# Four graph layers on one core: part of a gathered tile is fetched by SyncE and copied by VectorE instead

## The chip, the cores and the metric

One core of a Trainium2 chip runs the whole program in one launch. The metric is the device time in microseconds (us), from the start of the program to its end on that core. The kernel before took 8120.1 us (median of three runs, 8118.17 to 8121.1).

## The reference

Four message-passing layers over one graph of 12,500 nodes with 96 features, all float32. The 212,500 edges are padded to 416 groups of 512. Each layer gathers the rows of the edges' source nodes, forms a message per edge, sums the messages by destination, runs two 96 x 96 products per node, and ends in a layer norm. The layer that is changed has index 2; its message is the gathered row itself:

```python
pooled = jax.ops.segment_sum(feature[src], dst, num_segments=n_nodes)
pooled = pooled + (1.0 + eps[0]) * feature
h = jax.nn.relu(pooled @ W1 + b1) @ W2 + b2
...
h = (h - mean) * jax.lax.rsqrt(var + BN_EPS) * gamma + beta
return jax.nn.relu(h)
```

Layer 0 adds an edge term to the gathered row before a relu, layer 1 multiplies the gathered row by one, and layer 3 passes source and destination rows through a small network for each edge.

## The kernel before

**Tiles and groups.** Edges are sorted by destination and come in 416 groups of 512, a group being 4 tiles of 128 edges. 16 groups make a lap (`LAP`), and a layer has 26 laps. GpSimd gathers a tile by one indirect transfer (`gather`, L521 to L527): 128 rows of 96 numbers from a table in HBM into one of 8 slots of `gat`. Groups 0 to 14 of a lap are gathered so, 60 tiles. Group 15 is not gathered: the node features also lie in SBUF with nodes as columns (`nodes_a`, `nodes_b`), and ScalarE copies 320 of the group's 512 columns one at a time (L862), VectorE the other 192 (L1026), into `cols`. TensorE turns these into rows (`rows_of_columns`, L649) and ScalarE writes them to the ninth slot of `gat` (`write_rows`, L879).

**One step of layer 2.** For each group VectorE builds a one-hot matrix `hot` (L1033), TensorE waits for the group's gather and multiplies (four matmuls, L597), and VectorE adds the sum to a window of 64 nodes (L1051), which raises `window_added`. Each engine runs the same 16 steps per lap in a loop written out by hand (`laps`). Behind the add VectorE makes its 12 column copies, three quads of four, for the step that lies three ahead (`AHEAD`); a quad's node numbers come from `src_list` by one register load (L1014). ScalarE makes 20 copies, five quads, at each step.

**What waits for what.** GpSimd gathers into a slot once the group eight before has been added. SyncE's queue is in program order. In layer 2 it does this per lap: it loads the gather indices of one half-lap (L376) when the group that last used that half is added (group 15 for one half, group 7 for the other), and the two pieces of `src_list` (L387) when the copies that read them are done. ScalarE's `write_rows` stands at step 13 of a lap, behind TensorE's `rows_of_columns` at its own step 13, which needs all 512 columns; ScalarE's copies for the next lap come behind it. Once in a lap each engine also does one chunk of 500 nodes of the layer's two products (`mlp_chunk`: L620 and L629 on TensorE, L829 and L834 on ScalarE, L1109 on VectorE).

Of the kernel before, what the change touches and what calls it, by code (L numbers as in the profile page):

```python
# [32 lines left out]
ACT_QUADS = 80  # L33
AHEAD = 3


# [85 lines left out]


def column(place):

    return place % J * P + place // J


def build(nc, a, n_nodes, n_groups):
# [10 lines left out]
    with ExitStack() as ctx:  # L140
# [16 lines left out]
        cols = sb("cols", [D + 1, GE])  # L157
        src_list = sb("src_list", [1, GE], I32)
        attr = sb("attr", [P, SLOTS, GE])
        idx = sb("idx", [P, LAP, J], I32)  # L160
# [89 lines left out]
        cols_used = sem("cols_used")  # L250
        rows_made = sem("rows_made")
        row_loaded = [sem(f"row_loaded{q}") for q in range(ROWSLOTS)]

# [97 lines left out]
        def lap_value(g, l, per=1, plus=1):  # L351

            return g.uses(LAP).value(per, per * (l * LAPS + plus))

        def gathered_value(g, l):

            if g.slot(SLOTS) == SLOTS - 1:
                return lap_value(g, l, 16 * J)
            return slot_value(g, l, 16 * J)
# [8 lines left out]
        def _(sp):  # L368
# [10 lines left out]
            def load_list(l, g, h):  # L379
# [4 lines left out]
                for first, last in [(0, ACT_QUADS), (ACT_QUADS, QUADS)]:  # L384
# [3 lines left out]
                                 a["src_cols"][rows, bass.ds(group, J)].unsqueeze(0)).then_inc(list_loaded[h], 16)  # L388

            def load_attributes(l, g, early=False):  # L390
# [21 lines left out]
            for g in range(SLOTS):  # L412
                load_attributes(0, Step(g), True)

            sp.wait_ge(prep_done, 1)
# [32 lines left out]
            for l in range(4):  # L448
                with sp.If(general == 0):

                    sp_lag = SLOTS + 3
                    for g, c, stage in laps(sp, NCH, LAP, sp_lag):
                        early = l == 0 and g.i is None and g.const < SLOTS
                        if l and g.i is None and g.const == 0:
                            load_indices(l, g)
                        if g.slot(SLOTS) == SLOTS - 2 and g.back(-2).within(G):
                            load_indices(l, g.back(-2))
                        if g.slot(SLOTS) == 0 and g.within(G):
                            load_list(l, g, g.slot(LAP) // SLOTS)
# [12 lines left out]
                with sp.Else():  # L472
                    if l == 0:
# [28 lines left out]
        def _(pool):  # L502
# [17 lines left out]

            def gather(table, to, indices, done):  # L521

                for j in range(J):
                    pool.indirect_dma_start(  # L524
                        out=gat[:, to, j * D:(j + 1) * D], out_offset=None, in_=table,
                        in_offset=bass.IndirectOffsetOnAxis(ap=idx[:, indices, j:j + 1], axis=0),
                    ).then_inc(done, 16)  # L527

            def gather_group(l, table, g, early=False):
# [9 lines left out]
                pool.nop(nofuse=True)  # L539
                gather(table, q, g.slot(LAP), gathered[q])  # L540

# [44 lines left out]
        def _(pe):  # L586
# [80 lines left out]
            for l in range(4):  # L667
                lag = [1, 1, 0, 3][l]
                with pe.If(general == 0):
                    for s, c, stage in laps(pe, NCH, LAP, lag):  # L670
# [34 lines left out]
                        if g.within(G):  # L705
                            if l == 2:
                                q = gat_slot(g, l)
                                if copied(g, l):
                                    pe.wait_ge(rows_made, lap_value(g, l))
                                else:  # L710
                                    pe.wait_ge(gathered[q], gathered_value(g, l))
                                window_sums(l, g, gat[:, q, :])
                            else:
                                pe.wait_ge(msg_ready, g.value(1, n_attr[l] * G + 1))
                                window_sums(l, g, msg[:, g.slot(2), :])
                        if l == 1 and s.within(G):
# [3 lines left out]
                            else:  # L720
                                pe.wait_ge(gathered[s.slot(SLOTS)], gathered_value(s, l))
                            pe.wait_ge(window_added, s.value(1, l * G + SLOTS - 1))
                            pe.matmul(ps[s.slot(2)][:, WIN:WIN + J * D], ident[:, :], gat[:, gat_slot(s, l), :],  # L723
# [77 lines left out]
        def _(act):  # L801
# [65 lines left out]
            def write_rows(l, g):  # L867

                if l == 3:
# [10 lines left out]
                               ACT.Gelu if l == 1 else ACT.Identity).then_inc(rows_made, 1)  # L880

            for l in range(4):
                if l == 0:
# [10 lines left out]
                with act.If(general == 0):  # L894
                    for g in range(AHEAD):
                        copy_columns(l, Step(g))
                    for g, c, stage in laps(act, NCH, LAP, [1, 1, 1, 2][l]):
# [8 lines left out]
                        if g.within(G) and g.slot(LAP) == LAP - AHEAD:  # L906
                            write_rows(l, g)
                        if g.back(-AHEAD).within(G):
                            copy_columns(l, g.back(-AHEAD))
# [42 lines left out]
        def _(dve):  # L952
# [16 lines left out]
            dve.memset(hid[D:D + 1, :, :], 1.0)  # L969
            dve.memset(cols[D:D + 1, :], 1.0)  # L970
            link(dve.memset(AGG[0][:, NP:NP + WIN], 0.0))
            dve.wait_ge(bounds_spread, 1)
# [25 lines left out]
            for primed, by in [(window_added, SLOTS), (pre_ready, SLOTS), (slow_done, 1), (u_ready, PRIME),  # L998
                               (n_ready, PRIME), (r_ready, PRIME), (tx_ready, PRIME), (xc_ready, PRIME),
                               (tab_ready, PRIME), (cols_used, 1), (act_copied, 2), (dve_copied, 2)]:  # L1000
                dve.sem_inc(primed, by)
# [4 lines left out]
            def copy_columns(l, g):  # L1006
# [6 lines left out]
                def node_numbers(quad):  # L1013
# [4 lines left out]
                    return nodes  # L1018


                mine = edges_copied(position, LAP, ACT_QUADS, QUADS)
# [138 lines left out]
            for l in range(4):  # L1160
# [8 lines left out]
                with dve.If(general == 0):  # L1169
                    for s in range(AHEAD):  # L1170
                        copy_columns(l, Step(s))
                    for s, c, stage in laps(dve, NCH, LAP, lag):
                        if s.within(G):
# [5 lines left out]
                            elif l == 0:  # L1179
                                dve.wait_ge(gathered[to], gathered_value(s, l))  # L1180
                            if l == 0:
                                dve.wait_ge(attr_product, s.value(1, 1))
# [147 lines left out]
```

## Time and profile before

| what | value |
|---|---|
| time, median of 3 runs | 8120.1 us |
| time of the profiled execution | 8111.04 us |
| span in its profile | 8109.2 us |
| GpSimd's gathers, each layer | 1560, mean 945 to 948 ns |
| layer 2, first to last gather's start | 4056.9 to 6004.8 us |
| TensorE's granted clock in layer 2 | 0.50 |

The span is the part of the execution that the profiler's instructions cover; the profiled execution itself took 1.8 us more. Busy time counts what an engine executes, so a transfer that GpSimd or SyncE issues counts on GpSimd only. "Issue" is time in which an engine waited for nothing that the profile shows.

### The profile page before, as it was taken

How to read it: one execution, taken by the hardware profiler on the slowest of the kernel's cores; microseconds unless marked ns; L12 is line 12 of the kernel's file. 1: busy time of each engine (PE TensorE's matmuls, PEld its weight loads, DVE VectorE, ACT ScalarE, POOL GpSimd, SP SyncE). 2: the span in 40 equal slices, each digit the busy share in tenths (PEclk: the TensorE clock that was granted, in tenths of full speed). 3: DMA queues.
4: the chain of work that ended last, by engine and by line, in shares of the span. 5: the costliest groups of instructions: out<-in, count | busy, mean ns of one | idle time of the engine just before them, and what ended most of it. 6: DMA issues, size and time to landing. Idle time of an engine off the chain costs nothing. (4 is left out here: it accounts for less than half of the span.)

```text
span 8109.2 us, 225676 instructions
## 1 busy us (share of the span) xinstructions
PE 5554.3 (68%) x27150; PEld 4167.9 (51%) x27150; DVE 4550.5 (56%) x26678; ACT 4874.2 (60%) x34797; POOL 5968.3 (74%) x6357
## 2 busy tenths in 40 slices
PE   6878888888666766777734434433457888888888
PEld 6767667676444434444423333333345666666665
DVE  5555555555556556556544444444456666666666
ACT  5666666665555665565555555555556666666666
POOL 7777777776677777777677777777756777777775
PEclk9999999999975555555555555555568999989999
DMA  3222222222333333333222222222224555555554
GB/s 88 56 55 55 56 55 56 56 55 46 82 86 87 84 87 86 85 86 86 72 41 42 41 41 42 41 41 41 41 54 124 123 123 123 124 122 124 124 124 106
DMA packets 540566, 621.09 MB, mean 77 GB/s; under 512 B 249597, under 2 KB 425341, under 8 KB 538877
## 3 DMA queue, kind: packets, MB, share of 16 engines
q0 software_dynamic: 199680, 307.11, 19.3%
q1 hardware_dynamic: 339285, 296.64, 13.0%
q14 instruction: 1460, 11.96, 0.5%
q10 hardware_dynamic: 112, 4.92, 0.3%
q8 instruction: 29, 0.48, 0.0%
HBM read 583.46 MB, written 24.58 MB: 75 GB/s over the span
## 5 line engine op out<-in xcount | busy, mean ns | idle before, releaser
L862 ACT ACTIVATE cols<-nodes_b 96x1 f32 x16640 | 1994.5, 194 | 1004.2 <-issue 949.6
L862 ACT ACTIVATE cols<-nodes_a 96x1 f32 x16640 | 1993.2, 194 | 987.5 <-issue 984.4
L597 PEld LDWEIGHTS ps<-hot,msg 128*96 128x96 f32 x9984 | 1481.8, 238 | 1226.8 <-DVE msg L1188 629.5
L597 PE MATMUL ps<-hot,msg 128*96 128x64 f32 x9984 | 1604.1, 329 | 553.4 <-ACT msg L901 278.0
L524 POOL DMA_INDIRECT gat<-tab_x,idx x1560 | 1473.7, 945 | 504.4 <-issue 474.9
L524 POOL DMA_INDIRECT gat<-tab_a,idx x1560 | 1478.3, 948 | 485.0 <-issue 460.2
L524 POOL DMA_INDIRECT gat<-in_x,idx x1560 | 1476.1, 946 | 485.8 <-issue 473.7
L524 POOL DMA_INDIRECT gat<-tab_h,idx x1560 | 1475.3, 946 | 485.7 <-issue 461.5
L1026 DVE COPY cols<-nodes_b 96x1 f32 x9984 | 1202.2, 150 | 940.6 <-issue 939.6
L1026 DVE COPY cols<-nodes_a 96x1 f32 x9984 | 1202.8, 150 | 740.9 <-issue 738.3
L597 PE MATMUL ps<-hot,gat 128*96 128x64 f32 x3328 | 633.0, 373 | 1174.0 <-DMA gat<-tab_x,idx 914.3
L597 PEld LDWEIGHTS ps<-hot,gat 128*96 128x96 f32 x3328 | 561.7, 275 | 1314.1 <-issue 1067.7
L1033 DVE TENSOR_TENSOR hot<-ps,rel 128x256 f32<-128x256 f32 x1664 | 705.9, 424 | 324.5 <-issue 323.9
L604 PE MATMUL ps<-w,attr 33*128 33x96 f32 x3328 | 840.3, 431 | 15.9 <-DMA attr<-in_attr0T 15.9
L604 PEld LDWEIGHTS ps<-w,attr 33*128 33x128 f32 x3328 | 740.1, 325 | 132.3 <-issue 72.8
L723 PE MATMUL ps<-gat,ident 128*128 128x384 f32 x832 | 651.3, 885 | 163.0 <-DMA gat<-tab_h,idx 162.6
L1051 DVE TENSOR_TENSOR nodes_a<-nodes_a,ps 96x64 f32 x832 | 177.4, 213 | 621.7 <-PE ps L597 594.0
L689 PE MATMUL pre<-hotT,bwin 64*96 64x256 f32 x1664 | 301.5, 441 | 287.7 <-DVE hotT L1195 256.4
L604 PE MATMUL ps<-w,hid 97*128 97x96 f32 x3328 | 475.1, 291 | 0.0
L604 PEld LDWEIGHTS ps<-w,hid 97*128 97x128 f32 x3328 | 453.8, 211 | 2.6
L904 ACT ACTIVATE hid<-pre,w 96x512 f32<-96x512 f32 x416 | 280.8, 675 | 252.5 <-PE pre L695 145.3
L1188 DVE TENSOR_TENSOR msg<-ps,attr 128x384 f32<-128x384 f32 x416 | 230.6, 554 | 353.5 <-PE ps L723 351.2
(136 smaller groups left out, 4472.5 us busy)
## 6 DMA issues: line engine op xcount, KB each, us to landing
attr<-in_attr SPq DMA_DIRECT2D x832, 192.0 KB
drow<-in_dst_rows SPq DMA_DIRECT2D x832, 64.0 KB
attr<-in_attr0T SPq DMA_DIRECT2D x416, 64.0 KB
gat<-in_x,idx POOLq DMA_INDIRECT x1560
gat<-tab_h,idx POOLq DMA_INDIRECT x1560
gat<-tab_x,idx POOLq DMA_INDIRECT x1560
gat<-tab_a,idx POOLq DMA_INDIRECT x1560
bwin<-tab_b SPq DMA_DIRECT2D x832, 24.0 KB
```

The source lines that it names most:

```text
L524: pool.indirect_dma_start(out=gat[:, to, j * D:(j + 1) * D], out_offset=None, in_=table, in_offset=bass.IndirectOffsetOnAxis(ap=idx[:, ind ...
L597: mm = pe.matmul(ps[b][0:D, 0:WIN], lhs[:, j * D:(j + 1) * D], hot[:, g.slot(4), j * WIN:(j + 1) * WIN], start=(j == 0), stop=(j == J - 1))
L604: mm = pe.matmul(ps[bank][:, j * D:(j + 1) * D], lhs[:, j * P:(j + 1) * P], weights, start=True, stop=True)
L689: pe.matmul(pre[0:D, h, 0:GE // 2], bwin[half, rs, :], hotT[half, b, :], start=True, stop=False)
L723: pe.matmul(ps[s.slot(2)][:, WIN:WIN + J * D], ident[:, :], gat[:, gat_slot(s, l), :], start=True, stop=True).then_inc(rows_passed, 1)
L862: ins = act.activation(cols[0:D, column(place):column(place) + 1], XT[l][:, bass.ds(node, 1)], ACT.Identity)
L904: act.activation(hid[0:D, b, :].rearrange("d (h e) -> d h e", h=2), pre[0:D, :, 0:GE // 2], ACT.Relu, bias=wt("bm1")).then_inc(hid_ready, 1)
L1026: ins = dve.tensor_copy(cols[0:D, column(place):column(place) + 1], XT[l][:, bass.ds(node, 1)])
L1033: dve.tensor_tensor(hot[:, g.slot(4), :].rearrange("p (j w) -> p j w", j=J), ps[NUMBERS][:, 0:WIN].unsqueeze(1).to_broadcast([P, J, WIN]), ...
L1051: dve.tensor_tensor(window, window, ps[g.slot(2)][0:D, 0:WIN], ALU.add).then_inc(window_added, 1)
L1188: dve.tensor_tensor(msg[:, b, :], ps[b][:, WIN:WIN + J * D], attr[:, q, 0:J * D], ALU.mult).then_inc(msg_ready, 1)
```

## The change

In layer 2, GpSimd leaves out the fourth tile of group 14 in every lap (`SHORT_LAYERS`, `SHORT_GROUP`), so that it gathers 59 tiles a lap. The tile's first 64 rows are fetched by SyncE, one transfer of one row each, into the buffer `fetched_rows` (`fetch_rows`, with the quads spread over 14 of SyncE's steps by `rows_fetched`). For the other 64 VectorE copies the nodes' columns into `half_cols`, four at each step, with a register load of its own. TensorE turns `half_cols` into rows with one more matmul in `rows_of_columns`. ScalarE puts both halves into the slot of group 14 (`place_tile`, behind `write_rows`) and raises `tile_placed`, for which TensorE waits before group 14. SyncE loads the node numbers: 64 for itself once a lap, 32 for VectorE twice a lap. The diff, cut to its core:

```diff
+SHORT_LAYERS = (2,)
+SHORT_GROUP = 14
+HALF = P // 2
+FETCH_STEPS = 14
+FETCH_LAG = 6
...
+def rows_fetched(position):
...
+    quads = HALF // QUAD
+    mine = range(quads * position // FETCH_STEPS, quads * (position + 1) // FETCH_STEPS)
+    return [range(QUAD * q, QUAD * (q + 1)) for q in mine]
...
+            def load_half_list(at, group, loaded):
+                sp.dma_start(half_list[:, at].rearrange("a (p j) -> a p j", j=1),
+                             a["src_cols"][at, bass.ds(group, 1)].unsqueeze(0), allow_slow_non_contiguous=True
+                             ).then_inc(loaded, 16)
+            def load_copy_list(l, g, h):
+                sp.wait_ge(dve_copied, g.uses(LAP).value(2, 2 * l * LAPS + h + 1))
+                at = slice(HALF + h * (HALF // 2), HALF + (h + 1) * (HALF // 2))
+                load_half_list(at, g.uses(LAP).value(LAP * J, SHORT_GROUP * J + J - 1), copy_listed[h])
+            def fetch_rows(l, g):
+                position = g.slot(LAP)
+                if position == 0:
...
+                    sp.wait_ge(tile_placed, short_value(g, l))
...
+                    sp.wait_ge(fetch_listed, short_value(g, l, 16))
...
+                for quad in rows_fetched(position):
+                    _, nodes = nc.values_load_multi_w_load_instructions(
+                        half_list[0:1, quad.start:quad.stop], engines=(mybir.EngineType.SP,),
...
+                    for row, node in zip(quad, nodes):
+                        sp.dma_start(fetched_rows[row:row + 1, :], table[bass.ds(node, 1), :]
+                                     ).then_inc(row_fetched, 16)
+                if position == FETCH_STEPS:
...
+                        load_half_list(slice(0, HALF), group if last else g.uses(LAP).value(LAP * J, LAP * J + group),
+                                       fetch_listed)
...
                         if g.slot(SLOTS) == 0 and g.within(G):
                             load_list(l, g, g.slot(LAP) // SLOTS)
+                            if l in SHORT_LAYERS:
+                                load_copy_list(l, g, g.slot(LAP) // SLOTS)
...
+                        if l in SHORT_LAYERS and g.back(FETCH_LAG).within(G):
+                            fetch_rows(l, g.back(FETCH_LAG))
...
-                gather(table, q, g.slot(LAP), gathered[q])
+                gather(table, q, g.slot(LAP), gathered[q], J - 1 if short(g, l) else J)
...
             def rows_of_columns(l, g):
                 wait_copied(l, g)
                 weights, rows = (wt("Wpre", D + 1), D + 1) if l == 1 else (ident[0:D, 0:D], D)
+                if l in SHORT_LAYERS:
+
+                    pe.wait_ge(tile_placed, short_value(g, l))
+                    pe.matmul(ps[ROWS[l]][:, J * D:(J + 1) * D], half_cols[0:rows, :], weights, start=True, stop=True
+                              ).then_inc(half_product, 1)
...
+                                if short(g, l):
+                                    pe.wait_ge(tile_placed, short_value(g, l, plus=2))
                                 window_sums(l, g, gat[:, q, :])
...
+            def place_tile(l, g):
+
+                to = gat[:, SHORT_GROUP % SLOTS, (J - 1) * D:J * D]
+                act.wait_ge(window_added, g.uses(LAP).value(LAP, l * G + SHORT_GROUP + 1))
+                act.wait_ge(half_product, short_value(g, l))
+                act.activation(to[HALF:P, :], ps[ROWS[l]][HALF:P, J * D:(J + 1) * D],
+                               ACT.Gelu if l == 1 else ACT.Identity)
+                act.wait_ge(row_fetched, short_value(g, l, 16 * HALF))
+                act.activation(to[0:HALF, :], fetched_rows[:, :], ACT.Identity).then_inc(tile_placed, 1)
...
+                if l in SHORT_LAYERS:
+                    if position % SLOTS == 0:
+                        dve.wait_ge(copy_listed[position // SLOTS], short_value(g, l, 16))
+                        dve.nop(nofuse=True)
+                    quad = slice(HALF + QUAD * position, HALF + QUAD * (position + 1))
+                    _, nodes = nc.values_load_multi_w_load_instructions(
+                        half_list[0:1, quad], engines=(mybir.EngineType.DVE,),
...
+                    for k, node in enumerate(nodes):
+                        at = quad.start + k
+                        dve.tensor_copy(half_cols[0:D, at:at + 1], XT[l][:, bass.ds(node, 1)])
```

**SyncE, the loop of layer 2.** One pass from the wait for group 15 on. Before:

```order
L375 REGISTER_ALU
L376 ISA [waits window_added]
L376 DMA idx<-in_src_cols 128x32
L381 REGISTER_ALU
L387 ISA [waits dve_copied,act_copied]
L387 DMA src_list<-in_src_cols 1x40x4
L387 ISA
L387 DMA src_list<-in_src_cols 1x24x4
```

The same place in the change:

```order
L416 REGISTER_ALU
L417 ISA [waits window_added]
L417 DMA idx<-in_src_cols 128x32
L448 REGISTER_ALU
L450 REGISTER_ALU [waits tile_placed]
L454 TENSOR_LOAD half_list [waits fetch_listed]
L459 ISA
L459 DMA fetched_rows<-tab_x 1x96
L459 ISA
L459 DMA fetched_rows<-tab_x 1x96
L459 ISA
L459 DMA fetched_rows<-tab_x 1x96
```

The lists for the copying engines (L428, and L432 for VectorE's new one) now stand behind two quads of rows, and the next wait for a group's add stands behind nine. Between the wait for group 7 and the end of the lap's fetches lie the other seven quads.

**VectorE, one step of layer 2.** From the add of a window to the second list's load. Before:

```order
L1049 REGISTER_ALU [waits seg_done]
L1051 ISA [waits window_added]
L1051 TENSOR_TENSOR nodes_a<-nodes_a,ps 96x64
L1014 TENSOR_LOAD src_list x2
L1026 ISA
L1026 COPY cols<-nodes_b 96x1
```

In the change:

```order
L1170 REGISTER_ALU [waits seg_done]
L1172 ISA [waits window_added]
L1172 TENSOR_TENSOR nodes_a<-nodes_a,ps 96x64
L1134 TENSOR_LOAD half_list
L1140 ISA
L1140 COPY half_cols<-nodes_b 96x1
L1140 ISA
L1140 COPY half_cols<-nodes_b 96x1
L1140 ISA
L1140 COPY half_cols<-nodes_b 96x1
L1140 ISA
```

One load and four copies stand ahead of the three quads that were there, at every step, and nothing else of the step has moved.

**ScalarE, step 13 of a lap.** What follows the write of group 15's rows. Before:

```order
L878 ISA [waits cols_used]
L879 ACTIVATE gat<-ps 128x384 [waits window_added]
L847 REGISTER_ALU [waits cols_used]
L850 TENSOR_LOAD src_list [waits list_loaded0]
L850 TENSOR_LOAD src_list
```

In the change:

```order
L980 REGISTER_ALU [waits window_added]
L981 ACTIVATE gat<-ps 64x96 [waits half_product]
L983 ISA
L984 ACTIVATE gat<-fetched_rows 64x96 [waits row_fetched]
L941 REGISTER_ALU [waits cols_used]
L944 TENSOR_LOAD src_list [waits list_loaded0]
L944 TENSOR_LOAD src_list
```

The next lap's column copies on ScalarE now stand behind a wait for the 64 fetched rows.

## Rows read from the trace of the kernel before

**Rows 1.** The page, busy time of each engine over the whole span.
```profile
span 8109.2 us, 225676 instructions
PE 5554.3 (68%) x27150; PEld 4167.9 (51%) x27150; DVE 4550.5 (56%) x26678; ACT 4874.2 (60%) x34797; POOL 5968.3 (74%) x6357
```

**Rows 2.** Busy time in one stretch of layer 2: us, engines, clock, DMA share, GB/s.
```profile
4800.00:5200.00 400.00, 160.11 (x761) 130.26 (x759) 179.79 (x1201) 214.07 (x1717) 302.17 (x321) 0.50 0.21 41
```

**Rows 3.** The gathers of layer 2 (L524): duration min/median/max in ns, first and last start.
```profile
L524 POOL DMA_INDIRECT gat<-tab_x,idx x1560: 940/944/1985, 4056.9 to 6004.8; - x195
```

**Rows 4.** GpSimd in order of time, the end of layer 2.
```profile
start us, us, engine line op out<-in xcount [idle before <-releaser]
6003.60 0.95 POOL L524 DMA_INDIRECT gat<-tab_x,idx  x1 [0.30 <-issue]
6004.85 0.94 POOL L524 DMA_INDIRECT gat<-tab_x,idx  x1 [0.30 <-issue]
```

**Rows 5.** VectorE's groups of instructions from 4400 to 5600 us.
```profile
L1026 DVE COPY cols<-nodes_b 96x1 f32 x3072 | 371.1, 150 | 278.6 <-issue 278.6
L1051 DVE TENSOR_TENSOR nodes_a<-nodes_a,ps 96x64 f32 x257 | 55.4, 216 | 324.3 <-PE ps L597 318.4 <-issue 6.0
```

**Rows 6.** VectorE in order of time, in one lap of layer 2.
```profile
5000.67 0.22 DVE L1051 TENSOR_TENSOR nodes_a<-nodes_a,ps 96x64 f32 x1 [1.99 <-PE ps L597]
5001.53 0.49 DVE L1026 COPY cols<-nodes_b 96x1 f32 x4 [0.65 <-issue]
5002.37 0.95 DVE L1026 COPY cols<-nodes_b 96x1 f32 x8 [0.34 <-issue]
5003.30 0.42 DVE L1033 TENSOR_TENSOR hot<-ps,rel 128x256 f32<-128x256 f32 x1
...
5044.87 0.42 DVE L1033 TENSOR_TENSOR hot<-ps,rel 128x256 f32<-128x256 f32 x1 [3.34 <-issue]
```

**Rows 7.** ScalarE's groups of instructions from 4400 to 5600 us.
```profile
L862 ACT ACTIVATE cols<-nodes_b 96x1 f32 x5132 | 617.0, 194 | 383.9 <-issue 382.4
L829 ACT ACTIVATE buf_b<-pre,w 96x500 f32<-96x500 f32 x16 | 10.8, 672 | 94.7 <-PE pre L620 94.7
L834 ACT ACTIVATE nodes_a<-pre,w 96x500 f32 x16 | 10.8, 672 | 6.9 <-PE pre L629 6.9
L879 ACT ACTIVATE gat<-ps 128x384 f32<-128x384 f32 x16 | 7.8, 490 | 68.4 <-PE ps L653 68.4
```

**Rows 8.** ScalarE in order of time, step 13 of the lap of rows 6.
```profile
5027.17 0.49 ACT L879 ACTIVATE gat<-ps 128x384 f32<-128x384 f32 x1 [4.25 <-PE ps L653]
```

**Rows 9.** SyncE's queue in order of time, the same lap.
```profile
5001.06 0.34 SPq L376 DMA_DIRECT2D idx<-in_src_cols  x1
5001.72 1.70 SPq L387 DMA_DIRECT2D src_list<-in_src_cols  x2
5039.37 0.34 SPq L376 DMA_DIRECT2D idx<-in_src_cols  x1
5075.90 0.34 SPq L376 DMA_DIRECT2D idx<-in_src_cols  x1
```

**Rows 10.** What SyncE's queue waited for, 4400 to 5600 us: total, times, longest.
```profile
SPq L376 <- DVE nodes_a L1051: 1111.1, 32, 35.8
```

**Rows 11.** Issue times of SyncE's transfers by line, ns min/median/max, whole span.
```profile
L387 SPq DMA_DIRECT2D src_list<-in_src_cols x416: 690/758/3888, 31.1 to 8027.7; - x139
L425 SPq DMA_DIRECT2D drow<-in_dst_rows x832: 377/479/912, 6113.4 to 8073.2; - x167
L430 SPq DMA_DIRECT2D bwin<-tab_b x832: 362/511/1178, 6115.9 to 8075.1; - x167
```

**Rows 12.** SyncE's queue in order of time, one step of layer 3.
```profile
6900.25 1.16 SPq L425 DMA_DIRECT2D drow<-in_dst_rows  x2
6902.25 1.11 SPq L430 DMA_DIRECT2D bwin<-tab_b  x2
```

**Rows 13.** TensorE in order of time, groups 14 and 15 of the lap of rows 6.
```profile
5033.90 2.82 PE L597 MATMUL ps<-hot,gat 128*96 128x64 f32 x16 [3.59 <-DMA gat<-tab_x,idx]
```

**Rows 14.** The page, DMA issues: KB each, median us from issue to landing.
```profile
tab_b<-drow SPq DMA_DIRECT2D x25, 192.0 KB, 2.0
```

More of the change, by code:

```diff
@@ L121, in edges_copied @@
     return [range(QUAD * q, QUAD * (q + 1)) for q in mine]
+def rows_fetched(position):
+    if position >= FETCH_STEPS:
+        return []
+    quads = HALF // QUAD
+    mine = range(quads * position // FETCH_STEPS, quads * (position + 1) // FETCH_STEPS)
+    return [range(QUAD * q, QUAD * (q + 1)) for q in mine]
 def column(place):
@@ L158, in build @@
         src_list = sb("src_list", [1, GE], I32)
+        half_list = sb("half_list", [1, P], I32)
+        fetched_rows = sb("fetched_rows", [HALF, D])
+        half_cols = sb("half_cols", [D + 1, P])
         attr = sb("attr", [P, SLOTS, GE])
@@ L251, in build @@
         rows_made = sem("rows_made")
+        fetch_listed = sem("fetch_listed")
+        copy_listed = [sem(f"copy_listed{h}") for h in range(2)]
+        row_fetched = sem("row_fetched")
+        half_product = sem("half_product")
+        tile_placed = sem("tile_placed")
         row_loaded = [sem(f"row_loaded{q}") for q in range(ROWSLOTS)]
@@ L353, in lap_value, with short, short_laps, short_value @@
             return g.uses(LAP).value(per, per * (l * LAPS + plus))
+        def short(g, l):
+            return l in SHORT_LAYERS and g.slot(LAP) == SHORT_GROUP
+        def short_laps(l):
+            return LAPS * sum(k < l for k in SHORT_LAYERS)
+        def short_value(g, l, per=1, plus=1):
+            return g.uses(LAP).value(per, per * (short_laps(l) + plus))
         def gathered_value(g, l):
+            if g.slot(SLOTS) == SHORT_GROUP % SLOTS:
+                tiles = 2 * J - (l in SHORT_LAYERS)
+                first = sum(LAPS * (2 * J - (k in SHORT_LAYERS)) for k in range(l))
+                return g.uses(LAP).value(16 * tiles, 16 * (first + (tiles if g.slot(LAP) == SHORT_GROUP else J)))
             if g.slot(SLOTS) == SLOTS - 1:
@@ L388, in load_list @@
                                  a["src_cols"][rows, bass.ds(group, J)].unsqueeze(0)).then_inc(list_loaded[h], 16)
+            def load_half_list(at, group, loaded):
[9 more added lines that the diff above has]
+                if position == 0:
+                    if l and g.i is None and g.const == 0:
+                        sp.wait_ge(stored[0], stored_all(l - 1, 0))
+                        sp.wait_ge(stored[1], stored_all(l - 1, 1))
+                    sp.wait_ge(tile_placed, short_value(g, l))
+                    sp.nop(nofuse=True)
+                    sp.wait_ge(fetch_listed, short_value(g, l, 16))
+                    sp.nop(nofuse=True)
+                table = [a["x"], tab_h1, tab_x2][l]
+                for quad in rows_fetched(position):
+                    _, nodes = nc.values_load_multi_w_load_instructions(
+                        half_list[0:1, quad.start:quad.stop], engines=(mybir.EngineType.SP,),
+                        min_val=0, max_val=NP - 1,
+                        skip_runtime_bounds_check_because="src holds node numbers, as the row gathers take them")
+                    for row, node in zip(quad, nodes):
+                        sp.dma_start(fetched_rows[row:row + 1, :], table[bass.ds(node, 1), :]
+                                     ).then_inc(row_fetched, 16)
+                if position == FETCH_STEPS:
+                    last = g.i is None and g.const // LAP == LAPS - 1
+                    group = SHORT_GROUP * J + J - 1
+                    if not (last and l == SHORT_LAYERS[-1]):
+                        load_half_list(slice(0, HALF), group if last else g.uses(LAP).value(LAP * J, LAP * J + group),
+                                       fetch_listed)
             def load_attributes(l, g, early=False):
@@ L413, in _ @@
                 load_attributes(0, Step(g), True)
+            load_half_list(slice(0, HALF), SHORT_GROUP * J + J - 1, fetch_listed)
             sp.wait_ge(prep_done, 1)
@@ L519, in _, with gather @@
                                channel_multiplier=1).then_inc(pool_consts, 1)
-            def gather(table, to, indices, done):
-                for j in range(J):
+            def gather(table, to, indices, done, tiles=J):
+                for j in range(tiles):
                     pool.indirect_dma_start(
@@ L721, in _ @@
                                 pe.wait_ge(gathered[s.slot(SLOTS)], gathered_value(s, l))
+                            if short(s, l):
+                                pe.wait_ge(tile_placed, short_value(s, l, plus=2))
                             pe.wait_ge(window_added, s.value(1, l * G + SLOTS - 1))
@@ L907, in _ @@
                             write_rows(l, g)
+                        if l in SHORT_LAYERS and g.within(G) and g.slot(LAP) == LAP - AHEAD:
+                            place_tile(l, g)
                         if g.back(-AHEAD).within(G):
@@ L970, in _ @@
             dve.memset(cols[D:D + 1, :], 1.0)
+            dve.memset(half_cols[:, :], 1.0)
             link(dve.memset(AGG[0][:, NP:NP + WIN], 0.0))
@@ L999, in _ @@
                                (n_ready, PRIME), (r_ready, PRIME), (tx_ready, PRIME), (xc_ready, PRIME),
-                               (tab_ready, PRIME), (cols_used, 1), (act_copied, 2), (dve_copied, 2)]:
+                               (tab_ready, PRIME), (cols_used, 1), (act_copied, 2), (dve_copied, 2),
+                               (tile_placed, 1)]:
                 dve.sem_inc(primed, by)
@@ L1018, in node_numbers @@
                     return nodes
+                if l in SHORT_LAYERS:
[5 more added lines that the diff above has]
+                        half_list[0:1, quad], engines=(mybir.EngineType.DVE,),
+                        min_val=0, max_val=NP - 1,
+                        skip_runtime_bounds_check_because="src holds node numbers, as the row gathers take them")
+                    for k, node in enumerate(nodes):
+                        at = quad.start + k
+                        dve.tensor_copy(half_cols[0:D, at:at + 1], XT[l][:, bass.ds(node, 1)])
                 mine = edges_copied(position, LAP, ACT_QUADS, QUADS)
@@ L1180, in _ @@
                                 dve.wait_ge(gathered[to], gathered_value(s, l))
+                            if l == 0 and short(s, l):
+                                dve.wait_ge(tile_placed, short_value(s, l, plus=2))
                             if l == 0:
```

## Prediction

> **What bounds the kernel now.** I read the page first. No engine is busy for the whole span; GpSimd leads with 74% [rows 1], a share that its issue time understates. So I went to layer 2 alone. There GpSimd is busy 302 of 400 us, TensorE 160 at half clock, VectorE 180 and ScalarE 214 [rows 2]. The gathers of layer 2 start over 6004.8 - 4056.9 = 1947.9 us, and 1559 steps between 1560 gathers make 1.2495 us each [rows 3]. Two gathers in order of time show the same 1.25 us, 0.94 busy and 0.30 of issue, and the second is the last of the layer [rows 4]. If the mean over the layer equals the step of two neighbours, GpSimd never waits for a free slot. It sets the layer's length, and a lap takes 60 x 1.2495 = 75.0 us. The reader is to see that all others wait for it: VectorE for TensorE 318.4 us in 1200 [rows 5], and TensorE for a gather [rows 13].
>
> **What the change removes.** 26 gathers at 1.2495 us: 32.5 us, all of it on the path while GpSimd stays the slowest. A lap becomes 59 x 1.2495 = 73.7 us. The other terms decide whether VectorE, ScalarE and SyncE can each do a lap in that time.
>
> **VectorE.** A stretch of 1200 us holds 16 laps of 75.0. The wait for TensorE is 318.4 / 16 = 19.9 us a lap [rows 5], so VectorE needs 55.1 us; loop edges such as the 3.34 us ahead of one `hot` [rows 6] are inside it. A new quad has four copies, 0.49 us, and a load. In the stream a load costs the 0.34 us between quads; the first two behind the add cost 0.65 together [rows 6]. So a quad costs 0.83 us, and at most 0.49 + 0.65 = 1.14 if the new load stands alone for all of the 0.65. I take 0.83, as the three quads that are there come out so (0.65 + 0.49 + 0.34 + 0.95 = 2.43 us). 16 x 0.83 = 13.3 us a lap makes 68.4, at the upper bound 73.3; both are below 73.7. Its cover is the wait for TensorE. If that were gone, it would cost 0.83 us a group.
>
> **ScalarE.** It waits for TensorE 94.7 + 6.9 + 68.4 = 170.0 us in 16 laps, 10.6 a lap [rows 7]. New are two activations of 64 x 96; that of 128 x 384 takes 0.49 us, so I take 0.49 as the upper bound of each. From the slack 1.3 us go with the shorter lap and 1.0 with these; 8.3 are left for a wait for the rows. Behind that wait stand all column copies of the next lap, for which TensorE's step 13 waits.
>
> **SyncE, the term that decides.** Its queue waits 1111.1 of 1200 us [rows 10], so it has room; the question is the price of one row, issue to issue, with its address. No transfer of one row is in the trace. The nearest: two `bwin` transfers, also addressed by a register, take 1.11 us, less one of 0.51 makes 0.60; two `drow` 1.16 - 0.48 = 0.68; two `src_list`, which also go to a single partition, but in 40 and 24 pieces, 1.70 - 0.76 = 0.94 [rows 9, 11, 12]. Below, the least `bwin`, 0.36. I take 0.60, for the row address; 0.36 and 0.94 are the bounds. A register load on SyncE lies between the end of `drow` at 6901.41 and `bwin` at 6902.25: 0.84 us [rows 12]. Lists cost 0.94 each, the indices 5001.72 - 5001.06 = 0.66.
>
> The time table of a lap, by the old trace: group 7 is added at 5001.06, group 15 at 5039.37, the next group 7 at 5075.90 [rows 9]. After group 7 SyncE issues 0.66 of indices, two lists and the new one (2.8), 7 loads (5.9) and 28 rows (16.8): 26.2 us. A landing takes some 2.0 us [rows 14] and ScalarE's second half 0.5, so the tile is there at 5001.06 + 28.7 = 5029.8. ScalarE comes to the wait at 5027.17 + 0.49 + 0.49 = 5028.2 [rows 8] and stands 1.6 us, less than its 8.3. TensorE wants the tile at 5033.90 - 1.25 = 5032.65 [rows 13]: 2.9 us to spare. After group 15 come 3.5 us of indices and lists, 9 loads (7.6) and 36 rows (21.6), 32.7 us, against 36.5 until the next group 7. The whole cycle, if SyncE never waited, is 64 rows (38.4), 16 loads (13.4), 7.0 of indices and lists, 2.0 of landing, 0.5 of ScalarE, and 5.5 from TensorE's group 14 to the add of 15 (5033.90 to 5039.37): **66.8 us** against 73.7. The new 64-number list falls into the wait for group 15. So the whole gain stays up to a row price of (73.7 - 28.4) / 64 = 0.71 us, and none is left at (75.0 - 28.4) / 64 = 0.73.
>
> **Small terms.** One more matmul a lap on TensorE, which is busy 40% of the layer: nothing. The 26 x 64 transfers of 384 bytes go to DMA engines that are busy 21% [rows 2]: nothing. TensorE's wait for `tile_placed` at group 14: hidden by 2.9 us; up to some 25 us late it would still cost nothing, since GpSimd needs that slot only eight groups later (five gathered groups of 5.0 us at the least). The tail of the layer: in the last lap SyncE has no index loads to wait for, so the tile is early. The end of the layer moves up by the 32.5 us.
>
> **Sum.** The profiled execution took 8111.0 us, and 8111.0 - 32.5 = 8078.5. The median of the runs shown lies 9.1 us above it, so the forecast is 8120.1 - 32.5 = **8087.6 us, 0.40% less**. 0.2% (16 us) is about what a measurement of this kernel can tell from no change.
>
> **The rivals.**
> - *SyncE becomes the bound (slower).* If a transfer to one partition has its price by the destination, as `src_list` has, a row costs 0.94 us and the cycle 28.4 + 60.2 = 88.6 us. SyncE comes late to the wait for group 7, the tile comes late, group 15 is late, and the next fetch starts late. 13.6 us a lap over 26 laps, less some 25 us of slots that GpSimd has in hand once, make +329 us: 8449. It decides from 0.73 us a row on. For it: the destination. Against it: `src_list` is cut into many pieces, one row is not, and two of three neighbours are below 0.71. 15%; the near half of it (0.73 to 0.75 us) costs at most 10 us or so.
> - *VectorE becomes the bound (slower).* Beyond (75.0 - 55.1) / 16 = 1.24 us a quad. At twice my price, 1.66, a lap is 81.7 us: 6.7 x 26 - 25 = +149, 8269. Against it: no row gives more than 1.14. 7%.
> - *The gain is given back.* The row price comes out between 0.71 and 0.75, or the quad near 1.2, so that a lap stays at about 75 us: 8120. 10%.
> - *The gathers get longer (slower).* The 3072 copies in 16 laps already run beside gathers, and the gathers have a median of 944 ns with a least of 940 [rows 3, 5], so copies do not lengthen them. If each new copy did hold up GpSimd for its 0.15 us, 64 of them would make 9.6 us a lap, less 1.25: +217 us, 8337. 2%. The Trainium skill (SBUF — State Buffer, Who interferes with whom) has such a rule: a copy of VectorE in a two-port mode holds a port pair that GpSimd needs, and the one that comes second blocks fully. By that rule the time would be the 8337; the trace does not agree so far.
> - *The forecast.* GpSimd stays the bound: 66%.
>
> **Range and chances.** The likeliest case alone spans 8078 to 8098: the whole gain, 9 us for the difference between profile and median, or a third of the gain lost to a late start of a lap. With the case of no gain that is 76%; the low end of the slow cases, up to 8130, brings it to 8 in 10. Low end 8078, high end 8130. Faster: 66% and a little of the third case, 0.68. Same: 0.10. Slower: 0.22.
>
> **What would show it.** Right: the gathers of layer 2 number 1534 at a step of 1.25 us throughout, the starts span 1915 us; `fetched_rows` transfers stand 0.60 us apart; VectorE's wait for TensorE falls to some 5 us a lap; SyncE still waits for window adds. Wrong: gaps ahead of the gathers put down to a window add, SyncE's queue without waits, rows over 0.73 us apart, or TensorE waiting for ScalarE ahead of group 14 for longer each lap.

## The result, and the profile after

The changed kernel takes 8188.7 us (median of six runs, 8184.1 to 8194.6), the kernel before 8122.4 (six runs, 8118.2 to 8125.5): a ratio of 1.0080, 95% interval 1.0069 to 1.0091. It is 66 us slower where 32 us less was forecast, and outside the range of 8078 to 8130. Its profiled execution took 8186.5 us, with a span of 8184.8.

First, where along the span the time lies: the gathers of the changed kernel by layer, with minimum, median and maximum duration in ns, then first and last start.

```profile
L609 POOL DMA_INDIRECT gat<-in_x,idx x1560: 943/947/2642, 3.5 to 1967.9; - x195
L609 POOL DMA_INDIRECT gat<-tab_h,idx x1560: 943/947/1459, 2081.2 to 4035.5; - x195
L609 POOL DMA_INDIRECT gat<-tab_a,idx x1560: 942/947/1463, 6088.1 to 8135.0; - x195
L609 POOL DMA_INDIRECT gat<-tab_x,idx x1534: 943/947/1985, 4062.9 to 5982.5; - x192
```

The layer that was changed gained: `tab_x` spans 1919.6 us, against 1947.9 [rows 3]. The layer behind it, in which no instruction was changed, lost: `tab_a` spans 2046.9 us. The row of the kernel before that answers to it:

```profile
L524 POOL DMA_INDIRECT gat<-tab_a,idx x1560: 940/944/1398, 6112.4 to 8065.0; - x195
```

That was 1952.6 us. The 75.6 us between the two spans are +6.0 up to the first gather of layer 2, -28.3 in layer 2, -2.0 between the layers, +94.3 in layer 3 and +5.6 behind its last gather. The reader is to see that the forecast's layer came out nearly as forecast, and that the loss stands where nobody was looking.

**Layer 2.** Busy time in the stretch of rows 2, then GpSimd at the layer's end, SyncE's queue over the 36 rows behind group 15's add, what that queue waited for from 4400 to 5600 us, and groups of VectorE and ScalarE from the same 1200 us.

```profile
4800.00:5200.00 400.00, 163.85 (x770) 132.77 (x771) 223.27 (x1575) 221.19 (x1774) 302.36 (x321) 0.50 0.20 42
```
```profile
5981.23 0.94 POOL L609 DMA_INDIRECT gat<-tab_x,idx  x1 [0.30 <-issue]
5982.48 0.95 POOL L609 DMA_INDIRECT gat<-tab_x,idx  x1 [0.30 <-issue]
```
```profile
5034.39 3.76 SPq L459 DMA_DIRECT2D fetched_rows<-tab_x  x8
5038.46 1.78 SPq L428 DMA_DIRECT2D src_list<-in_src_cols  x2
5040.43 0.55 SPq L432 DMA_DIRECT2D half_list<-in_src_cols  x1
5041.92 15.55 SPq L459 DMA_DIRECT2D fetched_rows<-tab_x  x28
```
```profile
SPq L417 <- DVE nodes_a L1172: 472.0, 33, 18.7
```
```profile
L1140 DVE COPY half_cols<-nodes_b 96x1 f32 x1042 | 129.2, 150 | 117.4 <-issue 88.4 <-PE ps L743 29.0
L1172 DVE TENSOR_TENSOR nodes_a<-nodes_a,ps 96x64 f32 x260 | 55.4, 213 | 93.3 <-PE ps L682 79.1 <-issue 12.0
L984 ACT ACTIVATE gat<-fetched_rows 64x96 f32<-64x96 f32 x16 | 4.5, 283 | 0.2
```

GpSimd is as busy as in rows 2, with the same 0.30 us between gathers. VectorE's quads cost (129.2 + 88.4) / 1042 x 4 = 0.84 us. ScalarE's copy of the fetched rows waits 0.2 us in 16 laps, so they are always there. SyncE needs less than I gave it. The first quad of the 28 rows, by line, from its first to its last issue:

```profile
L459 SPq DMA_DIRECT2D fetched_rows<-tab_x x4: 225/228/268, 5041.9 to 5043.2; - x4
```

Three steps in 1.3 us make 0.43 us a row. The 15.55 us of the 28 rows are six quads with a load between each two, then three steps and one issue of 0.22: (15.55 - 1.3 - 0.22) / 6 = 2.34 us a quad, and 2.34 - 4 x 0.43 = 0.62 for the load. Its queue still waits 472 of 1200 us, where it waited 1111 [rows 10].

**Layer 3.** SyncE's queue at the end of a lap of the changed kernel, and at the end of one before: issue of the last transfer of a lap, and of the first of the next.

```profile
7077.02 0.36 SPq L526 DMA_DIRECT2D out_x<-nrm  x1
7080.62 0.36 SPq L478 DMA_DIRECT2D attr<-in_attr  x1
```
```profile
7060.09 0.37 SPq L445 DMA_DIRECT2D out_x<-nrm  x1
7061.28 0.34 SPq L399 DMA_DIRECT2D attr<-in_attr  x1
```

The same step takes 3.60 us and took 1.19. The chain of waits of the changed kernel shows what lies in it: the queue waits for nothing that the profile has, between two instructions of the loop's own line.

```profile
7077.51 0.06 SPq L109
7077.57 2.77 issue
7080.33 0.06 SPq L109
```

The instructions of that line from 6300 to 7900 us say it for every lap. The columns are count, duration in ns, first and last start; the first row is the branch back, the second the first instruction behind it. Changed kernel, then before:

```profile
L109 SPq COMPARE_BRANCH  x20: 50/55/63, 6350.3 to 7881.6; - x20
L109 SPq FUSED_REGOPS  x20: 56/56/56, 6353.4 to 7884.7; - x20
```
```profile
L100 SPq COMPARE_BRANCH  x21: 45/45/50, 6377.0 to 7892.9; - x21
L100 SPq FUSED_REGOPS  x21: 60/60/60, 6377.3 to 7893.2; - x21
```

3.1 us from branch to next instruction, against 0.3. Below I call this the stall, and give it as the time from the end of the branch to the next instruction, which lies some 0.05 us under the difference of starts; its mean is 2.95 us in the changed kernel (2.75 to 3.19) and 0.25 before, over the 22 times that layer 3's loop turns back. 22 x (2.95 - 0.25) = 59 us, of the 94. How the other 35 come about stays open; they go with what waits for the late queue. (A loop of two laps stands ahead of this one. It turns back once and stalls in both kernels, by 2.45 and 2.54 us, so it adds nothing to the difference.) Waits in layer 3, from 6300 to 8000 us, of the changed kernel and of before:

```profile
DVE hotT L1318 <- DMA bwin<-tab_b: 86.9, 66, 2.8
PE pre L779 <- DVE hotT L1318: 255.1, 171, 5.8
POOL gat L609 <- PE pre L785: 73.7, 63, 4.0
```
```profile
DVE hotT L1195 <- DMA bwin<-tab_b: 20.2, 34, 1.5
PE pre L689 <- DVE hotT L1195: 218.9, 174, 5.8
```

SyncE brings `bwin` late, VectorE makes `hotT` late, TensorE waits for that, and GpSimd, which before never stood more than 0.3 us behind TensorE, now waits for it up to 4.0 us at a time. TensorE's mean granted clock from 6300 to 7900 us, most of it at the 2.4 GHz level in both, is 0.89 after and was 0.92.

### The profile page after: what moved, and what is told of

Same layout as the page of the kernel before. It is cut to its first block and busy times, and to the rows that moved or that the text cites. A ratio compares the mean times of both kernels' runs of the same rounds, so it can differ in the third digit from the quotient of the medians.

```text
span 8184.8 us, 235595 instructions
## 1 busy us (share of the span) xinstructions
PE 5639.9 (69%) x27202; PEld 4224.8 (52%) x27202; DVE 4754.9 (58%) x28343; ACT 4886.8 (60%) x34849; POOL 5960.4 (73%) x6331
## 5 line engine op out<-in xcount | busy, mean ns | idle before, releaser
L682 PEld LDWEIGHTS ps<-hot,msg 128*96 128x96 f32 x9984 | 1499.0, 240 | 1243.2 <-DVE msg L1311 627.7
L609 POOL DMA_INDIRECT gat<-tab_x,idx x1534 | 1452.9, 947 | 494.1 <-issue 457.9
L689 PE MATMUL ps<-w,hid 97*128 97x96 f32 x3328 | 495.0, 299 | 0.0
L689 PEld LDWEIGHTS ps<-w,hid 97*128 97x128 f32 x3328 | 473.7, 219 | 2.9
L680 PE MATMUL ps<-iota,ident 128*96 128x448 f32 x832 | 434.2, 607 | 0.0
```

The source lines that it names most:

```text
L609: pool.indirect_dma_start(out=gat[:, to, j * D:(j + 1) * D], out_offset=None, in_=table, in_offset=bass.IndirectOffsetOnAxis(ap=idx[:, ind ...
L680: pe.matmul(ps[b][0:D, WIN:CB], ident[:, 0:D], iota[:, WIN:CB], start=True, stop=True)
L682: mm = pe.matmul(ps[b][0:D, 0:WIN], lhs[:, j * D:(j + 1) * D], hot[:, g.slot(4), j * WIN:(j + 1) * WIN], start=(j == 0), stop=(j == J - 1))
L689: mm = pe.matmul(ps[bank][:, j * D:(j + 1) * D], lhs[:, j * P:(j + 1) * P], weights, start=True, stop=True)
```

## The experiments

Kernels were timed beside the kernel before on the same chip; a ratio is against that. A "pad" is a number of semaphore instructions in a branch of SyncE's layer 2 code that is never taken. It executes nothing and moves the loop of layer 3 to a later place in SyncE's instruction stream.

**Theory:** the loop stalls because of where it lies. The change puts code of its own ahead of it; the loop itself has 348 instructions in both kernels. **Rivals:** the new buffers moved the others in SBUF; or the change left layer 3 some state or traffic. Places below are counted in SyncE's program from its start, a transfer with a register address as two (the trace shows a MOVE ahead of each): the loop starts at 1017 before and at 1675 in the changed kernel.

### The changed kernel with a pad of 366 (loop at 2041)

```diff
                 with sp.Else():
+                    if l == 2:
+                        for _ in range(366):
+                            sp.sem_inc(slow_off, 1)
```

> The changed kernel, with 366 semaphore increments put into a branch of SyncE's program that is never executed, ahead of layer 3. They only move the code of SyncE's layer 3 loop. Position theory: the 2.95 us stall at SyncE's loop edge in layer 3 comes from where the loop's code lies, and goes; layer 3 is back at 1953 us and the time is 8122 - 28 = 8094 us. Layout theory (the new buffers moved the others in SBUF) and aftermath theory (layer 2's fetches leave layer 3 slower): 8189 us, stall as before.

8072.4 us against 8106.0, ratio 0.9956 (0.9940 to 0.9973). The stall is 0.23 us. Its line and its gathers of layers 3 and 2:

```profile
L109 SPq COMPARE_BRANCH  x21: 45/45/50, 6337.5 to 7859.7; - x21
L109 SPq FUSED_REGOPS  x21: 60/60/60, 6337.8 to 7860.0; - x21
...
L612 POOL DMA_INDIRECT gat<-tab_a,idx x1560: 940/944/1357, 6075.8 to 8028.9; - x195
L612 POOL DMA_INDIRECT gat<-tab_x,idx x1534: 940/944/2024, 4054.7 to 5970.4; - x192
```

Layer 3 spans 1953.1 us again, layer 2 1915.7. So the change without its side effect does what was forecast. The gathers' median is 944 ns with the changed kernel's buffers, so the 947 of the changed kernel's first profile is not the change's doing.

### The kernel before with a pad of 658 (loop at 1675)

```diff
                 with sp.Else():
+                    if l == 2:
+                        for _ in range(658):
+                            sp.sem_inc(slow_off, 1)
```

> The kernel before, with 658 semaphore increments in a branch of SyncE's program that is never executed, so that its layer 3 loop lies where that of the changed kernel lies. Position theory: the stall of about 2.95 us appears at each edge of SyncE's loop in layer 3, and the time becomes 8122 + 94 = 8216 us. Layout and aftermath theories: 8122 us, edge 0.25 us.

8212.6 us against 8106.0, ratio 1.0129 (1.0112 to 1.0145).

```profile
L100 SPq COMPARE_BRANCH  x19: 50/58/63, 6374.3 to 7828.2; - x19
L100 SPq FUSED_REGOPS  x19: 56/56/56, 6377.4 to 7831.2; - x19
...
L527 POOL DMA_INDIRECT gat<-tab_a,idx x1560: 938/944/1461, 6110.9 to 8164.3; - x195
```

The stall is there, 2.95 us, 22 times, and layer 3 spans 2053.4 us, in a kernel that holds nothing of the change. That is 100.8 us more than without the pad, somewhat above the 94.3 of the changed kernel. Both directions are shown: another place takes the loss away, and the place alone brings it.

### The new buffers behind all others

```diff
-        half_list = sb("half_list", [1, P], I32)
-        fetched_rows = sb("fetched_rows", [HALF, D])
-        half_cols = sb("half_cols", [D + 1, P])
...
         w = sb("w", [P, WCOLS])
+        half_list = sb("half_list", [1, P], I32)
+        fetched_rows = sb("fetched_rows", [HALF, D])
+        half_cols = sb("half_cols", [D + 1, P])
```

> The changed kernel, with its three new buffers allocated behind all others, so that the others lie in SBUF as before. Layout theory: 8094 us. Position and aftermath theories: layer 3 stays at 2047 us; if the 3 ns that each gather has become longer come from the layout, 8189 - 19 = 8170 us, else 8189.

8165.8 us, ratio 1.0076 (1.0059 to 1.0093), stall 2.87 us, layer 3 2034.8 us. The rival of the buffers falls. (Layer 3 is 12 us shorter here than in the changed kernel's first profile; no run says why.)

### The changed kernel with the change switched off

```diff
-SHORT_LAYERS = (2,)
+SHORT_LAYERS = ()
```

> The changed kernel with no short layer: all 60 tiles are gathered in layer 2, no row fetched, no column copied; the buffers, semaphores and one list load stay. SyncE's layer 3 loop lies one instruction from its place in the kernel before. Position and aftermath theories: 8122 us, or up to 19 more if the 3 ns a gather come with the buffers. Layout theory: 8122 + 94 = 8216 us.

8104.9 us, ratio 0.9999 (0.9989 to 1.0008), stall 0.24 us with the loop at 1018. The buffers and semaphores alone cost nothing.

### Which places stall: pads of 100 and of 183

The edits are those of the first pad, with 100 (loop at 1775) and 183 (loop at 1858). The question is how fine the grid is in which the place counts.

> The changed kernel with 100 increments in the branch that is never executed. The loop of 348 instructions starts at place 1775 of SyncE's program. Three theories that fit the eight loops seen so far. Coarse steps (the loop stalls when it touches more than 3 stretches of 128 instructions, counted from a fixed offset) and page theory (more than 2 pages of 256): no stall at the edge, 0.25 us. Fine steps (more than 22 stretches of 16, or 11 of 32): stall of about 2.9 us.

> The same with 183, the loop starts at place 1858. Coarse steps of 128 and fine steps: stall of about 2.9 us at the edge, time as the changed kernel's. Page theory (at most 2 pages of 256): no stall, time 33 us below the kernel before.

One execution each, beside 8115.1 us for the kernel before: 8086.7 us without a stall (0.25 us, layer 3 1954.9), and 8164.8 with one of 2.97 us (layer 3 2033.8). More executions of the pad of 100 stand below. The line of the second:

```profile
L109 SPq COMPARE_BRANCH  x20: 50/58/63, 6340.1 to 7856.3; - x20
L109 SPq FUSED_REGOPS  x20: 60/60/60, 6342.9 to 7859.2; - x20
```

At 1858 the loop stalls, where the theory of pages of 256 instructions expected none. At 1775 it does not, where the theories of steps of 16 or 32 expected a stall. The coarse steps of the expectations gave both right: a loop stalls when it touches more than three stretches of 128 instructions. With stretches that begin 95 to 102 places past a multiple of 128, this fits all loops of layer 3 that ran, also those of the experiments below. One loop does not fit it: a two-lap loop of layer 1, 309 long, at 344, in the kernel that shortens layers 1 and 2, touches four and turned back in 0.26 us. I call the grid open, and the dependence on the place shown.

### A shorter loop

SyncE loads the first nodes of its windows four at a time, and the loop has 292 instructions instead of 348. A pad of 64 puts it at 1664.

```diff
-                first = sp.value_load(first_i[0:1, bass.ds(g.value(), 1)], min_val=0, max_val=N)
+                if g.slot(QUAD) == QUAD - 1 or g.i is None and g.const == 0:
+                    some = min(QUAD, G - g.const) if g.i is None else QUAD
+                    _, loaded = nc.values_load_multi_w_load_instructions(
+                        first_i[0:1, bass.ds(g.value(), some)], engines=(mybir.EngineType.SP,),
...
+                    row_firsts[:] = loaded
+                first = row_firsts[(g.slot(QUAD) + 1) % QUAD if row_firsts_whole(g) else g.const]
```

> The changed kernel with a shorter SyncE loop in layer 3: the windows' first nodes are loaded four at a time, as VectorE does, which leaves 292 instructions a lap, and 64 increments in the unexecuted branch put it where the theory of steps of 128 has the most room. SyncE also saves 12 loads of 0.84 us a lap. Position theory: no stall at the edge, 33 us below the kernel before (0.996). If SyncE's own work held up layer 3 as well, some microseconds more, since the gathers of layer 3 start 4.7 us further apart in all than 1560 steps of 1.2495 would need. If the stall belongs to every loop of over 257 instructions: 1.008.

8072.3 us, ratio 0.9945 (0.9929 to 0.9962), stall 0.26 us, layer 3 1953.6 us. SyncE's queue in layer 3 now waits more, as three loads in four are gone:

```profile
SPq L478 <- DVE nodes_a L1187: 165.5, 65, 5.5
SPq L417 <- PE pre L797: 58.2, 23, 4.6
SPq L417 <- PE pre L800: 9.4, 15, 0.9
```

That is 233 us in 1700, 10.3 a lap of 75.1. Does the stall still cost anything when the queue has that in hand? The same loop, with a pad of 11 (at 1611):

> The kernel with the short SyncE loop of 292 instructions, but with 11 increments instead of 64 in the branch that is never executed: the loop starts at place 1611 and touches a fourth stretch of 128. Steps theory: the stall of about 2.9 us is back at each edge of the short loop. Two theories of how 2.9 us of SyncE a lap became 3.6 us of layer 3 a lap. Full queue (SyncE has too little time left in a lap to catch up): this SyncE has about 10 us a lap more, so the cost falls to under 1 us a lap, and the time is at most 20 us above the short loop without stall, ratio 0.998 or less. Lump (a late transfer after the edge holds up the group after it, whatever SyncE has in hand): the cost stays, 90 us, ratio 1.006.

8074.5 us against 8105.6, ratio 0.9965 (0.9951 to 0.9979).

```profile
L109 SPq COMPARE_BRANCH  x21: 54/54/59, 6340.0 to 7850.9; - x21
L109 SPq FUSED_REGOPS  x21: 60/60/60, 6342.9 to 7853.7; - x21
...
L624 POOL DMA_INDIRECT gat<-tab_a,idx x1560: 940/944/1447, 6078.4 to 8030.0; - x195
SPq L478 <- DVE nodes_a L1187: 95.9, 31, 4.4
SPq L417 <- PE pre L797: 62.1, 23, 4.6
```

The stall is there at 2.85 us, every time, and layer 3 spans 1951.6 us. It came out of the waits, which fell from 10.3 to 7.0 us a lap. So the stall costs nothing where the queue waits 10 us a lap. The rival, that each stall is a lump on the path whatever the queue has in hand, falls.

It cost its time and more where the queue waited 4.6 us a lap, in the kernel before (the two lines stand under "Could the trace of before have shown it?"). The changed kernel, stall and all, waited for the same two things from 6300 to 8000 us:

```profile
SPq L478 <- DVE nodes_a L1172: 69.3, 41, 4.8
SPq L417 <- PE pre L782: 37.5, 20, 3.5
```

That is 4.9 us a lap of 78.7. The stall did not come out of these waits, though they are longer than it. So not all that a queue waits is time in hand; no run shows which part of it is.

### The shorter loop in the kernel before, and the pad of 100 timed

The same edit as above in the kernel before, with a pad of 1 (loop at 943), and the changed kernel with a pad of 100.

> The kernel before with the short SyncE loop alone (windows' first nodes loaded four at a time), at a place without a stall. If the short loop by itself gains: up to 5 us, which is what layer 3 lacks to the pace of its gathers, ratio 0.9995. If it gains nothing: 1.000.

> The changed kernel with 100 increments in the branch that is never executed, once seen with a profile, now timed: a second place without a stall. Position theory: 33 us below the kernel before, ratio 0.996, as with 366 increments.

8096.5 us, ratio 0.9991 (0.9982 to 1.0001): the shorter loop alone gives at most 0.2%. 8075.9 us, ratio 0.9962 (0.9948 to 0.9976): with the loop at a place without stall, the change gives 0.4%. These two and the run with the pad of 11 share the same executions of the kernel before (8105.6 us); the stalled short loop (8074.5) and the long loop without a stall (8075.9) take the same time.

### The change in layers 1 and 2

With the shorter loop and a pad of 64. `SHORT_LAYERS` is `(1, 2)`.

> The kernel of the run before this one with layers 1 and 2 both short, and no stall by the theory of steps of 128. It tests the prices on VectorE. In layer 1 VectorE waits for TensorE 276.3 us in 21.3 laps, so it needs 62.0 us of 75.0 a lap; 16 quads at 0.83 us make 75.3. By my prices layer 1 gains nothing (at most 0.3 us a lap lost, 8 us), and the time is that of layer 2 alone, 33 us below the kernel before or up to 8 less. If a quad cost much less than 0.83, 33 us more are gained (66 below); at 1.14 layer 1 gets 26 x 5.2 = 135 us longer.

8182.9 us, ratio 1.0079 (1.0062 to 1.0096), and SyncE stalls in neither layer.

```profile
L624 POOL DMA_INDIRECT gat<-tab_a,idx x1560: 940/945/1067, 6200.6 to 8150.9; - x195
L624 POOL DMA_INDIRECT gat<-tab_h,idx x1534: 939/945/1463, 2081.0 to 4128.4; - x192
...
POOL gat L624 <- DVE nodes_b L1187: 135.1, 88, 4.7
DVE msg L1326 <- PE ps L832: 105.8, 39, 4.9
```

Layer 1 got about 97 us longer (2047.4 us), where I had allowed 8 at most. GpSimd waits for VectorE's adds, 135.1 us from 2300 to 3900, which no gather did in layer 2 beyond 0.3 us; and VectorE waits 105.8 us for TensorE in the same stretch, some 5 us a lap. My reading is that they wait for each other in turn, so that the slack that is left in the sum cannot be used where it is needed; no run parts the two waits.

## Why the prediction was wrong

**The step that failed is the sum.** It set 8111.0 - 32.5 and took layers 0, 1 and 3 as unchanged, without a term for them. Layer 2's part of it measured -28.3 us in the first profile and -32.2 in the one at 944 ns a gather, against -32.5. Layer 3's part, taken as nothing, measured +94.3. "What the change adds" was read as what it executes. It also adds 658 instructions to SyncE's program ahead of a loop that it leaves alone, and the place of that loop had a price of 2.95 us a turn, against 0.25. No rival covered it: all four played in layer 2.

**Could the trace of before have shown it?** Yes, in part. VectorE stands 3.34 us ahead of one `hot` in rows 6, which I entered as a "loop edge" and took for a thing of VectorE; I did not ask why the edge of SyncE's loop cost a tenth of it. The plainest sign is in SyncE's own layer 3, before the change. Its two-lap loop (344 instructions, at 671) turned back once:

```profile
L97 SPq COMPARE_BRANCH  x1: 54/54/54, 6221.7 to 6221.7; - x1
L97 SPq FUSED_REGOPS  x1: 56/56/56, 6224.3 to 6224.3; - x1
```

That is a stall of 2.54 us, where the loop right behind it, four instructions longer, at 1017, turned in 0.25. Two loops of nearly the same length and work, at two places, differ tenfold. And the change lengthened SyncE's code ahead of the second. The layer 3 queue was readable too: before, it waited 57.8 + 45.1 us in 1700, 4.6 a lap. That is little, but more than a stall, so this number alone would not have told the cost.

```profile
SPq L399 <- DVE nodes_a L1051: 57.8, 42, 3.0
SPq L376 <- PE pre L692: 45.1, 21, 3.7
```

**GpSimd as the bound of layer 2:** right. The step stayed 1.25 us, the end came earlier by the 26 gathers.

**VectorE:** right. 0.83 us a quad was forecast and 0.84 measured; the wait for TensorE fell from 19.9 us a lap to (79.1 + 29.0) / 16.3 = 6.6, where some 5 were expected.

**ScalarE:** right, and on the safe side: 0.25 and 0.28 us for the two activations where 0.49 was the bound, and no wait for the rows.

**SyncE, "the term that decides":** the conclusion held, both sizes were too high, 0.43 us for 0.60 a row and 0.62 for 0.84 a load. From the end of a quad's last issue to the next quad's first the load took 2.34 - 1.3 - 0.22 = 0.82 us, nearly the 0.84 of rows 12; but part of that gap is the step that each row has anyway, and I counted it in both terms. The cycle is then 64 x 0.43 + 16 x 0.62 = 37.4 us with the 15.0 of lists, landing and the rest: 52.4 us instead of 66.8. The rival "SyncE becomes the bound" had its 0.94 us from `src_list`, which is cut into 40 and 24 pieces; one row took less than half of that.

**"The gathers get longer":** did not happen. With 1024 more copies in 16 laps the median is 944 ns as before. The Trainium skill (SBUF — State Buffer, Who interferes with whom) ties its rule to copies in a two-port mode. The trace agrees with no such blocking by these 96 x 1 copies, and does not show in which mode they ran; the sum by that rule would have been 8337 us.

**What stays open.** How 59 us of stall become 94 in layer 3: the late `bwin` and TensorE's clock go with it, and no run parted them; only that a freer queue removes all of it is shown. Why the 4.6 us that the queue waited a lap did not take up the stall. And the grid of places.

## What to carry to other kernels

When a change adds code to an engine, count it as an edit to every loop that lies behind it on that engine: look at the branch back of each loop in the trace before and after, and try a pad in a branch that is never taken before judging the change. Here the same edit measured 1.008 at one place and 0.996 at another. A stall at a loop's edge was free where the engine's queue waited 10.3 us a lap and was not where it waited 4.6, so fewer instructions in a loop protect against it by leaving the queue more slack; they do not prevent it, as the loop of 292 at 1611 shows. And slack that is added up over a lap is an upper bound of what a new term may cost; layer 1 gave out with 5 us a lap left.

## What the runs showed of the hardware

SyncE takes 0.23 to 0.25 us to turn back in a loop of 348 instructions at some places of its program (1017, 1018, 1775, 2041), and 2.87 to 2.97 us on average at others (1675, 1858); the same holds for one of 292 (0.25 to 0.26 us at 943, 1664 and 2320, 2.85 at 1611). Where a loop of layer 3 stalls, it does so at each of its 22 turns, by 2.5 to 3.5 us. In the kernel before, the loops of VectorE (534 to 653 instructions) and of ScalarE (730 to 770) stand 2.4 to 4.2 us at every turn in every layer, and SyncE's loops of 26 to 92 never more than 0.27.

The Trainium skill (Runtime: NRT & Kernel Launch, Instruction fetch mechanics) says that an engine's instruction memory is refilled in blocks of 256 instructions, two of which it holds, and that a taken branch to a place outside them has to wait for a fetch. The trace agrees with a wait that hangs on the place, and with one at every turn of the loops longer than 512. It disagrees with pages of 256 as the only grid. The loop of 292 at 1611 touches a third page only if a page ends within its first 35 places, the one of 348 at 1675 only if a page ends within its first 91, and pages that end every 256 places cannot do both (after an end between 1612 and 1646 the next lies at 1868 or later, and 1675 wants one by 1766). Yet both loops stall.

A transfer of one row of 96 numbers issues in 0.22 us on SyncE, and the next follows after 0.43 with its address, where a `bwin` takes 0.51 us to issue [rows 11].
